# Four graph layers on one core: layers 1 to 3 add a step's four items to the accumulators as one window, and layer 2 sums gathered and edge rows in four instructions

## The chip, the cores and the metric

The kernel runs on one core of one Trainium2 chip. The metric is the time of one execution in microseconds of the device; a profile gives the span from the first to the last instruction of the same execution. In the rows PE is TensorE, PEld its weight loads, DVE VectorE, ACT ScalarE, POOL GpSimd and SP SyncE. A q behind a name is the engine's sequencer or its DMA issue.

## What is computed

Four graph layers run one after another over 6250 nodes of 128 features and 100,000 edges, whose destinations come sorted (and are uneven: many edges at low nodes). Each layer normalises x, applies relu, passes messages along the edges and adds the result to x. Cut to what matters:

```python
edge_index = jnp.stack([src, dst])
h = jnp.maximum(_layernorm(x, axis=-1), 0.0)
x = x + _L0_gnn_ref(h, edge_index, edge_weight, ...)
h = jnp.maximum(_layernorm(x, axis=-1), 0.0)
x = x + _L1_gnn_ref(h, edge_index, ...)
h = jnp.maximum(_layernorm(x, axis=-1), 0.0)
x = x + _L2_gnn_ref(h, edge_index, edge_attr_64, ...)
h = jnp.maximum(_layernorm(x, axis=-1), 0.0)
x = x + _L3_gnn_ref(h, node_vec1, src, dst, edge_attr_4, edge_attr_8, ...)
# layer 1
messages = relu(x @ W_msg.T + b_msg)
aggregated = segment_sum(messages[src], dst)
# layer 2
msg_in = concatenate([h[src], h[dst], e])
messages = (silu(msg_in @ w1 + b1) @ w2 + b2) * sigmoid(msg_in @ wg + bg)
agg = segment_sum(messages, dst) / maximum(degree, 1)
# layer 3: per edge, weights from 8 scalars through a small network,
# times the source's 32 scalars and 32 vectors, times 4 edge attributes
ns, nv = segment_sum(mid_scal, dst), segment_sum(mid_vec, dst)
```

## The kernel before

**Rows and items.** The 100,000 edges stand in 782 rows of 128 (`ROWS`). Nodes stand in 49 blocks of 128 (`NB`), and `NBT` is 50. An item is a row paired with a block that it has edges for; a row that spans two blocks gives two items. There are 832 items (`ITEMS`), in 208 steps of four (`QUADS`), and 196 quads of rows (`ROWS4`). Tables made on the chip tell for each item its block (`blk_row`), its row (`row_row`), and for each edge of it where the destination stands in the block (`rel_it`). Engines read four steps' entries of these tables into registers at once (`top`, a load of 16 registers) and address memory with them.

**A layer 1 to 3** has three stages: `node_tables` computes what is gathered per node and stores it as a table in DRAM, the edge stage (`edges1`, `edges2`, `edges3`) goes over the items, and `node_updates` turns the sums `acc` (one block of 128 nodes x 129, 128 or 256 values per node block) into the new x. All engines meet at a barrier behind each stage.

**The edge stages.** GpSimd gathers the 128 source rows of each edge row (line 759, indirect DMA, one instruction per row, or in layer 2 per item), up to eight quads ahead in layers 1 and 3 (`AHEAD`), four in layer 2. It waits for a semaphore that tells that a slot is free, `agg_done`, `eg_done` or `prod_done` of the layer, and takes its instructions in order. For each item VectorE writes a one-hot matrix of edges by nodes of the block (`onehot4`, line 1484, and `spread` in layer 2, line 1582; four items per instruction). TensorE multiplies it with the messages into PSUM, each item at its own place (lines 843, 952 and 990), and VectorE adds each of the four results to `acc` at the item's block: `add_item`, line 1497, four instructions per step, each waiting for the one before by `acc_done`, since two items can have the same block.

**Layer 2** is a pipeline over nine steps: VectorE sums the gathered 256 values per edge and the edge product that an earlier stage left in DRAM (line 1618, both operands in SBUF, 128x1024), TensorE transposes the one-hots and multiplies them with the destination's values (lines 914 and 925), VectorE adds both (line 1598, its first operand in PSUM), ScalarE applies Silu and Tanh, TensorE multiplies with w2, VectorE multiplies with the gate (line 1609), and TensorE sums (line 952). Each engine goes through its steps in the order of `body`; on VectorE that is the two additions, add 0, the gate product, add 1, the sum of gathered and edge rows, add 2, the one-hots of the next step, add 3.

**Layer 3** computes on VectorE the products of weights and gathered values (lines 1657, 1663, first operand in PSUM) and then, with both operands in SBUF, lines 1675, 1679, 1681 and 1684. ScalarE scales into `msg3` (lines 1194 and 1198) and TensorE sums (line 990). The steps of rows end after quad 196, those of items after 208, here as in layer 1.

## Time and profile before

| | |
|---|---|
| median of 3 runs | 5305.25 us (5304.94 to 5318.56) |
| profiled execution | 5305.98 us, span 5304.3 us |
| granted TensorE clock, mean | 0.771 |
| busy | PE 4046.9 (76%), DVE 3445.2 (65%), POOL 3739.3 (70%), ACT 1880.8 (35%) us |
| edge stages by their gathers | layer 1 from 1833.3, layer 2 from 2972.7, layer 3 from 4209.1 us |
| last gather starts | 2831.3, 4083.1, 5216.9 us |

Shares of the span are means over stages with different limits, so the stages have to be read one by one. A gather's row on POOL is the time in which GpSimd works on the instruction, not the transfer. "Issue" as a releaser means that the engine waited for nothing that the profile shows. The clock is the share of full speed that was granted to TensorE.

### The profile page before, as it was taken

How to read it: one execution, taken by the hardware profiler on the slowest of the kernel's cores; microseconds unless marked ns; L12 is line 12 of the kernel's file. 1: busy time of each engine (PE TensorE's matmuls, PEld its weight loads, DVE VectorE, ACT ScalarE, POOL GpSimd, SP SyncE). 2: the span in 40 equal slices, each digit the busy share in tenths (PEclk: the TensorE clock that was granted, in tenths of full speed). 3: DMA queues.
4: the chain of work that ended last, by engine and by line, in shares of the span. 5: the costliest groups of instructions: out<-in, count | busy, mean ns of one | idle time of the engine just before them, and what ended most of it. 6: DMA issues, size and time to landing. Idle time of an engine off the chain costs nothing. (4 is left out here: it accounts for less than half of the span.)

```text
span 5304.3 us, 109574 instructions
## 1 busy us (share of the span) xinstructions
PE 4046.9 (76%) x21313; PEld 3103.8 (59%) x21314; DVE 3445.2 (65%) x11120; ACT 1880.8 (35%) x5384; POOL 3739.3 (70%) x3284
## 2 busy tenths in 40 slices
PE   2888888888884466666666899999998778777787
PEld 2666666666663344444445677777776555555556
DVE  6665555565553633333335788888887688888886
ACT  3322222222221122222222443434333455555553
POOL 1888888888885377777773477777776277777772
PEclk8555555555555678888888999999999888888889
DMA  5666565665656266666663566666665233323332
GB/s 175 103 90 92 90 92 90 92 90 89 93 89 124 64 179 178 180 180 180 180 180 101 158 201 197 199 199 197 195 199 167 74 57 56 56 56 56 56 56 58
DMA packets 937554, 658.88 MB, mean 124 GB/s; under 512 B 402828, under 2 KB 878955, under 8 KB 934290
## 3 DMA queue, kind: packets, MB, share of 16 engines
q0 software_dynamic: 212176, 281.46, 26.2%
q1 hardware_dynamic: 722294, 372.22, 26.2%
q10 hardware_dynamic: 2812, 2.00, 0.2%
q8 instruction: 118, 1.93, 0.2%
q14 instruction: 154, 1.26, 0.1%
HBM read 462.32 MB, written 224.57 MB: 129 GB/s over the span
## 5 line engine op out<-in xcount | busy, mean ns | idle before, releaser
L727 POOL DMA_INDIRECT sums<-work,idx x832 | 1285.5, 1545 | 323.6 <-issue 180.6
L1497 DVE TENSOR_TENSOR x_and_big<-psum,x_and_big 128x129 f32 (+2 forms) x2496 | 825.9, 331 | 707.0 <-PE psum L843 488.6
L759 POOL DMA_INDIRECT G<-table,src_it x832 | 858.1, 1031 | 324.2 <-issue 253.2
L759 POOL DMA_INDIRECT G<-table,work x782 | 770.7, 986 | 269.9 <-issue 234.7
L759 POOL DMA_INDIRECT x_and_big<-table,work x782 | 761.1, 973 | 272.9 <-issue 237.4
L896 PE MATMUL psum<-work 128*128 128x128 f32 x1664 | 629.5, 481 | 189.5 <-DVE work L1544 166.2
L1144 ACT ACTIVATE work<-psum,work 128x128 f32<-128x128 f32 x832 | 305.4, 367 | 1068.6 <-PE psum L888 1068.3
L896 PEld LDWEIGHTS psum<-work 128*128 128x128 f32 x1664 | 413.2, 308 | 377.4 <-DVE work L1544 373.3
L843 PE MATMUL psum<-x_and_big,oh 128*128 x1664 | 325.8, 356 | 372.3 <-DMA x_and_big<-table,work 263.0
L990 PE MATMUL psum<-x_and_big,oh 128*128 x1664 | 505.6, 458 | 128.4 <-DVE x_and_big L1684 117.8
L888 PE MATMUL psum<-x_and_big,work 128*128 x1664 | 590.4, 458 | 0.0
L843 PEld LDWEIGHTS psum<-x_and_big,oh 128*128 128x128 f32 x1664 | 277.5, 252 | 462.9 <-issue 462.9
L1536 DVE TENSOR_SCALAR work<-G,src_it 128x128 f32<-128x128 int32 x832 | 270.5, 325 | 394.0 <-PE psum L896 387.5
L990 PEld LDWEIGHTS psum<-x_and_big,oh 128*128 128x128 f32 x1664 | 359.8, 227 | 215.2 <-issue 161.6
L888 PEld LDWEIGHTS psum<-x_and_big,work 128*128 128x128 f32 x1664 | 413.3, 308 | 33.4 <-issue 9.3
L880 PE MATMUL psum<-ident,oh 128*128 128x128 f32 x832 | 366.2, 440 | 86.8 <-issue 31.8
L1167 ACT ACTIVATE work<-work 128x512 f32<-128x512 f32 x208 | 131.2, 631 | 658.4 <-DVE work L1598 658.4
L925 PE MATMUL psum<-x_and_big 128*128 x2496 | 345.1, 281 | 20.5 <-DVE work L1598 20.2
L1544 DVE COPY work<-psum 128x128 f32<-128x128 f32 x832 | 242.7, 292 | 179.1 <-DMA sums<-work,idx 175.3
L1618 DVE TENSOR_TENSOR work<-work,G 128x1024 f32<-128x1024 f32 x208 | 254.6, 1224 | 139.8 <-DMA G<-table,src_it 136.9
L1194 ACT ACTIVATE x_and_big<-work 128x64 f32<-128x64 f32 x784 | 208.6, 336 | 368.9 <-DVE work L1663 368.9
L1484 DVE TENSOR_TENSOR oh<-iota,rel_it 128x512 f32<-128x512 f32 x416 | 284.9, 685 | 82.9 <-issue 78.6
(240 smaller groups left out, 7284.9 us busy)
## 6 DMA issues: line engine op xcount, KB each, us to landing
work<-e_pre SPq DMA_DIRECT2D x832, 128.0 KB
e_pre<-work SPq DMA_DIRECT2D x196, 512.0 KB
G<-e_meta SPq DMA_DIRECT2D x832, 64.0 KB, 3.1
work<-e_a SPq DMA_DIRECT2D x195, 128.0 KB
e_a<-in_edge_attr_dram SPq DMA_DIRECT2D x51, 488.0 KB
sums<-work,idx POOLq DMA_INDIRECT x832
G<-table,src_it POOLq DMA_INDIRECT x832
sums<-x_and_big POOLq DMA_DIRECT2D x4, 3264.0 KB
```

Source lines behind the costliest of these rows:

```text
L727: pool.indirect_dma_start(sums[k % COPIES], bass.IndirectOffsetOnAxis(ap=idx[:, k:k + 1], axis=0), z_out[:, k, :], None, compute_op=ALU.ad ...
L759: pool.indirect_dma_start(to, None, tab, bass.IndirectOffsetOnAxis(ap=of[:, n:n + 1], axis=0)).then_inc(quad_in[n // 4 % AHEAD], 16)
L843: mm = t.matmul(bank[2 * o + j // 2][:, j % 2 * wid:(j % 2 + 1) * wid], oh[:, (k - 1) % 4 * 4 + j, :], at(G1, slot), start=True, stop=True)
L880: t.transpose(bank[s % 2][:, 0:P], oh[:, s, :], ident[:]).then_inc(ph["t_done"], 1)
L888: t.matmul(bank[2 + s % 2][:, 0:P], ohT[:, s % 4, :], at(Tz, b), start=True, stop=True).then_inc(ph["row_done"], 1)
L896: t.matmul(bank[4 + s % 2][:, 0:P], same[:, s % 4, :], scaled[:, s % 4, :], start=True, stop=True).then_inc(ph["sum_done"], 1)
L925: mm = t.matmul(pre_bank(half)[:, j % 2 * 256:j % 2 * 256 + 256], ohT2[:, (k - 1) % 2, j, :], Qp[:, bass.ds(b, 1), piece * 256:(piece + 1) ...
L990: mm = t.matmul(bank[4 + k % 2 * 2 + j // 2][:, j % 2 * 256:j % 2 * 256 + 256], oh[:, k % 4 * 4 + j, :], at(msg3, slot), start=True, stop= ...
L1144: a.activation(scaled[:, s % 4, :], bank[2 + s % 2][:, 0:P], ACT.Copy, scale=w_it[:, bass.ds(n - 4, 1)]).then_inc(ph["w_done"], 1)
L1484: v.tensor_tensor(oh[:, k % 4 * 4:k % 4 * 4 + 4, :], iota[:].unsqueeze(1).broadcast_to([P, 4, P]), rel_it[:, bass.ds(q * 4, 4)].unsqueeze( ...
L1497: v.tensor_tensor(to, ps, to, ALU.add).then_inc(EDGE[layer]["acc_done"], 1)
L1536: v.tensor_scalar(same[:, s % 4, :], src_b[:, s, :], src_it[:, bass.ds(n - 1, 1)], None, ALU.is_equal).then_inc(ph["same_ready"], 1)
```

## The change

- `add_window` takes the place of `add_item`: one instruction per step adds a window of four consecutive blocks in PSUM to `acc[b : b + 4]`, where b is the block of the step's first item. TensorE writes item j not at place j but at the slot (block of item j minus b), 0 to 3, which it loads from a new table `slot_row` (a second register load per four steps), and sums items of one block in PSUM.
- So slots have to be zero before: in layer 1 by two matmuls with zeros (one row, 258 columns), in layers 2 and 3 by a ScalarE copy of a zero into slots 1 to 3 (128x384 and 128x768), announced by `zero_done`; slot 0 is overwritten by the first item.
- Layer 2's sum of gathered and edge rows is four instructions of 128x256 in place of one of 128x1024.
- Around it: `acc` has three more blocks, `KEEP` falls from 22 to 16 (six more blocks of X are put aside during layer 3), the block plan takes at least one item per block, `slot_row` is computed at setup, and two semaphores are merged.

```diff
-BIGW = NBT * 512
+ACCB = NBT + 3
+BIGW = NBT * 512 + 3 * 128
-KEEP = (NBT * (D + L3W) - RING3 * L3W) // D
+KEEP = (NBT * D + (NBT - 3) * L3W - RING3 * L3W) // D
...
+        win1 = [psum[:, i * 1024:(i + 1) * 1024].rearrange("p (s f) -> p s f", f=256)[:, :, 0:129] for i in range(2)]
+        win2 = [bank[6 + i].rearrange("p (s f) -> p s f", f=P) for i in range(2)]
+        win3 = [psum[:, (4 + 2 * i) * 512:(6 + 2 * i) * 512].rearrange("p (s f) -> p s f", f=256) for i in range(2)]
...
+            def window(win, j, reg):
+                return win[:, 0, :] if j == 0 else at(win, pe.snap(reg, min_val=0, max_val=3))
...
 def edges1():   # TensorE
                     pe.load(regs, row_row[0:1, bass.ds(item + (LEAD - 4), RING)])
+                    pe.load(slots, slot_row[0:1, bass.ds(item + (LEAD - 4), RING)])
...
-                            pe.wait_ge(ph["acc_done"], 4 * q - 8)
+                            pe.wait_ge(ph["acc_done"], q - 2)
                         pe.wait_ge(ph["oh_ready"], q)
+                        for lo in (0, 2):
+                            t.matmul(win1[o][:, lo:lo + 2, :], zeros_b[0:1, :],
+                                     ones_b[0:1, 0:1].unsqueeze(2).broadcast_to([1, 2, wid]), start=True, stop=True)
                         for j in range(4):
-                            mm = t.matmul(bank[2 * o + j // 2][:, j % 2 * wid:(j % 2 + 1) * wid], oh[:, (k - 1) % 4 * 4 + j, :],
-                                          at(G1, slot), start=True, stop=True)
+                            mm = t.matmul(window(win1[o], j, slots[k % 4 * 4 + j]), oh[:, (k - 1) % 4 * 4 + j, :],
+                                          at(G1, slot), start=False, stop=True, skip_group_check=True)
...
 def edges2():   # TensorE; edges3 alike, with win3 and msg3
-                        if item(8):
-                            pe.wait_ge(ph["acc_done"], 4 * q - 28)
+                        pe.wait_ge(zero_done, q - 5)
                         pe.wait_ge(ph["msg_done"], q - 5)
                         for j in range(4):
-                            mm = t.matmul(bank[6 + (k - 6) % 2][:, j * P:(j + 1) * P], oh2(k - 6)[:, j, :],
-                                          msg2[:, (k - 6) % 3, j, :], start=True, stop=True)
+                            mm = t.matmul(window(win2[(k - 6) % 2], j, slots[k % 4 * 4 + j]), oh2(k - 6)[:, j, :],
+                                          msg2[:, (k - 6) % 3, j, :], start=(j == 0), stop=True, skip_group_check=True)
...
 def edges2():   # ScalarE, ahead of the Silu
+                    if item(6):
+                        if item(8):
+                            act.wait_ge(ph["acc_done"], q - 7)
+                        a.activation(win2[(k - 6) % 2][:, 1:4, :], nothing(3, P), ACT.Copy).then_inc(zero_done, 1)
...
 def edges3():   # ScalarE, first in the step
+                    if item(4):
+                        if item(6):
+                            act.wait_ge(ph["acc_done"], q - 5)
+                        a.activation(win3[k % 2][:, 1:4, :], nothing(3, L3W), ACT.Copy).then_inc(zero_done, 1)
...
+            link(v.tensor_scalar(D_[:, 0:NB], D_[:, 0:NB], 1.0, None, ALU.max))
...
-            def add_item(layer, reg, ps, before):
+            def add_window(layer, reg, win, landed_quads, before):
                 b = dve.snap(reg, min_val=0, max_val=NB)
-                to = at(acc[layer], b)
+                to = acc[layer][:, bass.ds(b, 4), :]
+                dve.wait_ge(EDGE[layer]["agg_done"], landed_quads)
                 if before is not None:
                     dve.wait_ge(EDGE[layer]["acc_done"], before)
-                v.tensor_tensor(to, ps, to, ALU.add).then_inc(EDGE[layer]["acc_done"], 1)
+                v.tensor_tensor(to, win, to, ALU.add).then_inc(EDGE[layer]["acc_done"], 1)
...
 def edges2():   # VectorE
-                        to = E2[:, (k - 1) % 2, :, :].rearrange("p j f -> p (j f)")
-                        v.tensor_tensor(to, to, G[:, (k - 1) % 4 * 4:(k - 1) % 4 * 4 + 4, :].rearrange("p j f -> p (j f)"),
-                                        ALU.add).then_inc(ph["eg_done"], 1)
-                    if item(7):
-                        add(2)
+                        for j in range(4):
+                            to = E2[:, (k - 1) % 2, j, :]
+                            last = v.tensor_tensor(to, to, G[:, (k - 1) % 4 * 4 + j, :], ALU.add)
+                        last.then_inc(ph["eg_done"], 1)
```

How the order moves. First VectorE in layer 2's steps, before; ISA rows compute an address, L1598 are the two additions, L1618 the sum of gathered and edge rows, L1582 the next one-hots, L1497 the adds to `acc`:

```order
L1598 TENSOR_TENSOR work<-psum,work 128x512 x2
L1497 ISA
L1497 TENSOR_TENSOR x_and_big<-psum,x_and_big 128x128
L1609 SCALAR_TENSOR_TENSOR work<-x_and_big,psum 128x512
L1497 ISA
L1497 TENSOR_TENSOR x_and_big<-psum,x_and_big 128x128
L1618 TENSOR_TENSOR work<-work,G 128x1024
L1497 ISA
L1497 TENSOR_TENSOR x_and_big<-psum,x_and_big 128x128
L1582 TENSOR_TENSOR oh<-iota,rel_it 128x512
```

And the same place after the change (L1627 are the two additions, L1531 the window, L1637 the gate product, L1645 the four sums, L1614 the one-hots):

```order
L1627 TENSOR_TENSOR work<-psum,work 128x512 x2
L1531 ISA
L1531 TENSOR_TENSOR x_and_big<-psum,x_and_big 128x512
L1637 SCALAR_TENSOR_TENSOR work<-x_and_big,psum 128x512
L1645 TENSOR_TENSOR work<-work,G 128x256 x4
```

The adds that stood between the other instructions are gone, and the four sums and the one-hots follow one another.

Second, TensorE in layer 1 at a step that begins with a register load, before (L843 sums by one-hot, L842 computes the slot's address, L851 and L861 make the edge products for layer 2):

```order
L861 MATMUL psum<-We,work 128x256 x4
L830 TENSOR_LOAD row_row
L842 ISA
L843 MATMUL psum<-x_and_big,oh 128x129
L842 ISA
L843 MATMUL psum<-x_and_big,oh 128x129
L842 ISA
```

and after (L876 is L861, L858 is L843, L854 the two zeroing matmuls):

```order
L876 MATMUL psum<-We,work 128x256 x4
L841 TENSOR_LOAD item_rows
L842 TENSOR_LOAD item_rows
L854 MATMUL psum<-ones_b,zeros_b 128x2x129 x2
L857 ISA
L858 MATMUL psum<-x_and_big,oh 128x129
L857 ISA
L858 ISA
L858 MATMUL psum<-x_and_big,oh 128x129
```

A second load, the zeroing and one more address per item stand ahead of the sums.

Third, VectorE in layer 3, before (L1484 one-hots, L1675 to L1684 with both operands in SBUF):

```order
L1484 TENSOR_TENSOR oh<-iota,rel_it 128x512
L1674 ISA
L1675 TENSOR_TENSOR work<-work 128x256
L1493 ISA
L1497 ISA
L1497 TENSOR_TENSOR x_and_big<-psum,x_and_big 128x256
L1679 TENSOR_TENSOR x_and_big<-work 128x4x64
```

and after (L1517, L1690 and L1692 are L1484, L1675 and L1679):

```order
L1517 TENSOR_TENSOR oh<-iota,rel_it 128x512
L1689 ISA
L1690 TENSOR_TENSOR work<-work 128x256
L1692 TENSOR_TENSOR x_and_big<-work 128x4x64
L1693 REGISTER_ALU
L1694 TENSOR_TENSOR work<-work 128x128
```

The add stands at the step's start, and these instructions follow one another.

## Rows read from the trace of the kernel before

**Rows 1.** Windows by stage: gathers of layer 1, of layer 2, of layer 3.
```profile
core 0: us, PE busy (x) PEld busy (x) DVE busy (x) ACT busy (x) POOL busy (x), PEclk, DMA share, GB/s
1833.00:2833.00 1000.00, 634.45 (x3501) 481.46 (x3502) 351.25 (x973) 285.29 (x583) 761.07 (x782) 0.81 0.61 179
...
2972.00:4085.00 1113.00, 1005.35 (x7599) 817.61 (x7599) 909.28 (x1838) 441.67 (x827) 858.14 (x832) 0.98 0.67 198
...
4209.00:5218.00 1009.00, 798.65 (x4084) 580.95 (x4084) 864.34 (x2324) 529.05 (x1945) 770.67 (x782) 0.85 0.30 56
```

**Rows 2.** Line 759, gathers: duration ns min/median/max, first and last start us; who waited.
```profile
L759 POOL DMA_INDIRECT G<-table,src_it x832: 942/946/1995, 2972.7 to 4083.1; - x167
L759 POOL DMA_INDIRECT x_and_big<-table,work x782: 940/944/1458, 1833.3 to 2831.3; - x196
L759 POOL DMA_INDIRECT G<-table,work x782: 940/944/1466, 4209.1 to 5216.9; - x196
...
  DVE work L1618: 136.9, 142
```

**Rows 3.** Groups of the page, section 5: busy us, mean ns, idle before and releaser.
```profile
L759 POOL DMA_INDIRECT G<-table,src_it x832 | 858.1, 1031 | 324.2 <-issue 253.2
L759 POOL DMA_INDIRECT G<-table,work x782 | 770.7, 986 | 269.9 <-issue 234.7
L759 POOL DMA_INDIRECT x_and_big<-table,work x782 | 761.1, 973 | 272.9 <-issue 237.4
...
L1618 DVE TENSOR_TENSOR work<-work,G 128x1024 f32<-128x1024 f32 x208 | 254.6, 1224 | 139.8 <-DMA G<-table,src_it 136.9
```

**Rows 4.** Timeline, edges 2, one quad: start us, us, engine line op.
```profile
3663.78 0.94 POOL L759 DMA_INDIRECT G<-table,src_it  x1 [0.30 <-issue]
...
3664.16 1.23 DVE L1618 TENSOR_TENSOR work<-work,G 128x1024 f32<-128x1024 f32 x1 [0.81 <-DMA G<-table,src_it]
...
3665.02 1.18 POOL L759 DMA_INDIRECT G<-table,src_it  x1 [0.30 <-issue]
...
3666.30 1.28 DVE L1598 TENSOR_TENSOR work<-psum,work 128x512 f32<-128x512 f32 x2
3666.50 0.96 POOL L759 DMA_INDIRECT G<-table,src_it  x1 [0.30 <-issue]
```

**Rows 5.** Timeline, edges 3: two instructions with both inputs in SBUF, back to back.
```profile
4701.57 0.68 DVE L1484 TENSOR_TENSOR oh<-iota,rel_it 128x512 f32<-128x512 f32 x1
4701.98 1.09 POOL L759 DMA_INDIRECT G<-table,work  x1 [0.30 <-issue]
...
4702.17 0.41 DVE L1675 TENSOR_TENSOR work<-work 128x256 f32<-128x256 f32 x1
```

**Rows 6.** Groups by form: adds to acc, ScalarE's copies, the nearest zeroing matmul.
```profile
L1497 DVE TENSOR_TENSOR x_and_big<-psum,x_and_big 128x128 f32 x832 | 234.8, 282 | 14.6 <-PE psum L952 11.1 <-DVE x_and_big L1497 2.9
...
L1162 ACT ACTIVATE x_and_big<-psum 128x512 f32<-128x512 f32 x208 | 122.3, 588 | 13.1 <-PE psum L935 13.0
...
L942 PE MATMUL psum<-bias,ones_b 3*128 3x512 bf16 x208 | 80.7, 388 | 3.6 <-DVE work L1609 3.6
```

**Rows 7.** Timeline, tail of edges 1: first and last one-hot (ten steps apart), TensorE.
```profile
2835.26 0.69 DVE L1484 TENSOR_TENSOR oh<-iota,rel_it 128x512 f32<-128x512 f32 x1
...
2853.62 1.16 PE L843 MATMUL psum<-x_and_big,oh 128*128 x8 [0.46 <-DVE x_and_big L1497]
...
2861.33 0.68 DVE L1484 TENSOR_TENSOR oh<-iota,rel_it 128x512 f32<-128x512 f32 x1
```

**Rows 8.** Line 905, TensorE's register loads from the block table.
```profile
L905 PEldq TENSOR_LOAD <-blk_row x53: 1102/1107/1121, 2972.5 to 4080.3; - x53
```

**Rows 9.** Timeline, tail of edges 3: first and last one-hot (nine steps apart), TensorE.
```profile
5228.08 0.68 DVE L1484 TENSOR_TENSOR oh<-iota,rel_it 128x512 f32<-128x512 f32 x1
...
5244.02 1.99 PE L990 MATMUL psum<-x_and_big,oh 128*128 x8 [1.12 <-DVE x_and_big L1497]
...
5253.86 0.68 DVE L1484 TENSOR_TENSOR oh<-iota,rel_it 128x512 f32<-128x512 f32 x1
```

More of the change, by code:

```diff
@@ L823, in node_tables @@
                 barrier(pe)
+            slots = [pe.alloc_register(f"slot_{k}") for k in range(RING)]
+            def window(win, j, reg):
+                return win[:, 0, :] if j == 0 else at(win, pe.snap(reg, min_val=0, max_val=3))
             def edges1():
@@ L905, in top @@
                     pe.load(regs, blk_row[0:1, bass.ds(item + (LEAD - 4), RING)])
+                    pe.load(slots, slot_row[0:1, bass.ds(item + (LEAD - 24), RING)])
                 def body(q, k, row, item):
@@ L964, in top @@
                     pe.load(regs, row_row[0:1, bass.ds(item + (LEAD - 16), RING)])
+                    pe.load(slots, slot_row[0:1, bass.ds(item + (LEAD - 16), RING)])
                 def body(q, k, row, item):
@@ L1511, in body @@
                     if live(2):
[L1512 to L1514 removed]
+                        add_window(1, regs[k % 4 * 4], win1[k % 2], q - 1, q - 2 if live(3) else None)
                 quad_steps(dve, 2, top, body, 4)
@@ L1665, in body @@
                         last.then_inc(ph["prod_done"], 1)
-                    if item(5):
-                        add(2)
                     if item(1):
```

78 lines of the change are left out of this document (32 added, 46 removed).

## The prediction

> **What bounds the kernel now.** I read the windows by stage first. Layers 1, 2 and 3 spend 1000, 1113 and 1009 us in the stages in which rows are gathered, and no compute engine is full there: VectorE is busy for 351, 909 and 864 us, TensorE for 634, 1005 and 799 us at a mean granted clock of 0.81, 0.98 and 0.85 of full speed, that is at 2.4 GHz with stretches at 1.2 GHz between [rows 1]. Then GpSimd's line. It starts 782, 832 and 782 gathers, and the first and last start divided by their number give one per 1.28, 1.34 and 1.29 us [rows 2]. The gather itself takes 0.94 us (median) and the engine's idle time before it is almost all "issue", about 0.30 us each time: it waits for no one [rows 2, 3]. So the gathers' cadence, four per step of four items, is the bound: 4 x 1.246 = 4.98 us a step if none is stretched. They are stretched: the means are 973, 1031 and 986 ns against medians of 944, 946 and 944, and maxima go to 1995 [rows 2, 3]. The difference times the count is (973 - 944) x 782 = 23 us in layer 1, (1031 - 946) x 832 = 71 us in layer 2, (986 - 944) x 782 = 33 us in layer 3.
>
> The timeline shows what stretches them. A gather that starts at 3665.02, inside L1618's 3664.16 to 3665.39, takes 1.18 and ends at 3666.20, which is 0.81 after L1618's end; an undisturbed one takes 0.94, so it needs something of VectorE's at 0.13 after its start and gets it when L1618 ends [rows 4]. L1618 reads both inputs from SBUF. The gather at 3666.50 has this moment inside L1598, whose first input is in PSUM, and takes 0.96: no stretch [rows 4]. In layer 3 the one-hot L1484 (both inputs in SBUF) holds a gather of 4701.98 until 4702.25; the gather ends 0.82 later although L1675, again with two inputs in SBUF, has run since 4702.17 [rows 5].
>
> **The change part by part.** *Four sums instead of one (layer 2).* L1618's 1.22 us [rows 3] becomes four of 256 elements. L1675 has that form, 0.41 long, and starts 0.08 before its predecessor ends [rows 5], so the pieces end at about 0.41, 0.75, 1.08 and 1.42 after the first starts, and the spread (0.68) follows until about 2.02. VectorE pays 0.2 us a step for it, off the path. By [rows 5] a waiting gather is let in at the first of these ends. In the typical quad the last gather's data arrives about 1.95 us after it ends and releases L1618 (idle 0.81 for the DMA), and the next gather but one asks at 3665.02 + 0.13, 0.99 after L1618's start [rows 4]. It waits 0.24 now and about 0.1 to the third end then; its successor asks 1.23 later, behind the spread's end. VectorE waits for the DMA in 142 of 208 steps [rows 2]; in the others it is late and the request falls anywhere: then 0.33 (half the squares of the pieces and the spread over 1.246, 0.39, less what one hit spares the next). With 70% of steps typical: 0.7 x 0.12 + 0.3 x 0.33 = 0.18 us a step, 38 us, and 4 more because TensorE recovers more slowly (below). 71 - 42 = **29 us gained**. Bounds: all 71, and -10 if requests fall evenly (0.39 x 208 = 81).
>
> *Adds by window.* Layer 2 replaces four adds of 0.282 [rows 6] by one of 512 elements, 0.68 as L1598's [rows 4]; VectorE has less work, but it isn't the bound, so nothing is gained while gathers run. The wide adds hold VectorE longer in one piece, yet their first input is in PSUM, as L1598's: no stretch. What moves is the one-hot, L1484, 0.68 long [rows 5]. In layer 1 it comes earlier after its matmuls, since four spaced adds become one. If requests fell evenly, 0.68 / 1.246 of the steps would be hit for 0.34 us: 0.19 us x 196 = 37 us, where 23 are seen; the present phase is a lucky one. I take 31, **8 lost**; bounds -23 (never hit) to +14. In layer 3 the adds that stood between the five instructions with two SBUF inputs (0.68, twice 0.41, twice 0.28) are gone, and even arrival would cost 0.39 x 196 = 76 us against 33 seen; I take 42, nearer to the row than to the even case, **9 lost**, bounds -33 to +43.
>
> *Tails.* Rows fill 196 quads and items 208, so layers 1 and 3 have about 13 steps after the last gather, paced by VectorE and TensorE. In layer 1 ten steps take 26.07 us, 2.6 each [rows 7]. Then VectorE needs 0.69 + 0.69 and a quarter of its register load; TensorE 1.16 for the four matmuls [rows 7], about 0.3 for two zeroing matmuls (L942, 512 bf16 columns at 0.39, is the nearest; bounds 0.2 to 0.6 [rows 6]) and a quarter of two register loads of 1.10 [rows 8]: 2.0 a step, 13 x 0.6 = **8 gained**. In layer 3 nine steps take 25.78, 2.86 each [rows 9]; then the loop over two windows is 1.99 for TensorE [rows 9], 1.22 for an add of 1024 elements (as L1618), ScalarE's zeros of 768 elements at 1.5 times L1162's 0.59 [rows 6], 0.9, and four hand-overs of 0.1: 4.5 / 2 = 2.25, with the second load 2.4. 13 x 0.46 = **6 gained**, and 1 in layer 2's drain.
>
> *ScalarE's zeros* while gathers run: 384 elements, about 0.45 us, in layer 2, where ScalarE is busy 442 of 1113 us, and 0.9 in layer 3, where it is busy 529 of 1009 [rows 1]. Behind them on its queue stand the Silu of layer 2, which waits for VectorE anyway, and the transposed attributes of layer 3; the matmuls that wait for the zeros are summed one step later. Nothing, while a step has 2 us to spare. *A second register load* on TensorE per four steps, 1.10 us [rows 8]: in layer 2 TensorE idles 108 of 1113 us and 52 loads are 57: hidden, with little left. *Setup*: a maximum, two subtractions and a drained wait, some 0.7 each, **3 lost** (0 to 5). *Six more blocks of X* are put aside before layer 3 and brought back: the copy goes out ahead of stores that wait for ScalarE, and the reload lands before block 16 is reached: nothing.
>
> The sum: -29 + 8 + 9 - 8 - 6 - 1 + 3 = -24. The profiled execution took 5305.98 (span 5304.3), which is 0.7 over the median of 5305.25, so it is used as it stands: 5306 - 24 = **5282 us**.
>
> **A rule against the change.** L1618 starts at 3664.16 inside the gather of 3663.78 to 3664.72 and takes its usual 1.23 [rows 4]: a gather under way does not hold VectorE up. The Trainium skill (SBUF — State Buffer, "Who interferes with whom") says that whoever of the two starts first has the shared ports for its whole instruction and the other blocks fully; by that, pieces behind an admitted gather would wait for its end. The trace does not agree for the present form.
>
> **The rivals.**
> (a) *A gather let in between the pieces stops the rest.* Pieces left over wait 0.81 [rows 4], VectorE's step grows from 909 / 208 = 4.37 to about 5.2 with its loads, the pace of now: layer 2 gains nothing, 5306 + 8 + 9 - 15 + 3 = 5311. Against: [rows 4]. 5%. The skill's rule above is this one.
> (b) *The four pieces don't let go between them*, since each starts before the last ends. A request at 0.97 then waits until 1.42 and not 1.22: 0.2 x 208 = 42 lost where 29 were to be gained, 5282 + 71 = 5353, slower. It decides from the point at which a gather asking in piece 1 ends more than 0.45 + 0.81 after asking. Against: [rows 5]. The change would then not do what it says. 5%.
> (c) *TensorE becomes the bound*, in layer 3: 799 busy, 2 x 49 loads x 1.10 = 108 and register work of some 29 make 936 of 1009 us [rows 1, 8]. It decides if the granted clock falls below 0.78 there, from the present 0.85; at 0.72 the 799 become 943, the stage 1080 in place of 1018 and the total 5344. 4%.
> (d) *Phases turn out evenly*: layer 2 keeps 50 us of stretch, layer 1 37, layer 3 53: -21 + 14 + 20 - 12 = 5307. For: the phase is set by arrivals that vary. 16%.
> (e) *Phases stay as good or better*: layers 1 and 3 lose nothing, layer 2 keeps 30 and tails give 20: 5306 - 41 - 20 = 5245. 18%.
> The forecast has 52%, with its own range of 5265 to 5297.
>
> **How the numbers follow.** A measurement of this kernel tells 0.3%, 16 us, from no change: faster is below 5290. That takes some 80% of the forecast's 52% and nearly all of (e): 0.59. Slower is above 5321: (b), most of (c), a fifth of (d): 0.12. The rest, 0.29, is the same. The range runs from 5240, a little under (e), to 5314, over (a) and (d), and leaves out (b), (c) and the bounds of all three layers at once.
>
> **What would show it.** Right: the mean of layer 2's gathers falls from 1031 to about 996, with no maximum above 1.6 us; those of layers 1 and 3 rise to about 984 and 998; GpSimd still waits only for issue; tails of about 27 and 41 us after the last gather. Wrong: the four pieces longer than 0.45 each (a), gathers ending 0.81 after the fourth piece only (b), GpSimd waiting for a step's release in layer 3 (c).

## The result, and the profile after

| | before | changed |
|---|---|---|
| median | 5306.8 us (8 runs, 5299.5 to 5318.8) | 5264.0 us (8 runs, 5256.5 to 5274.3) |
| ratio | | 0.9917, 95% interval 0.9905 to 0.9930 |
| profiled span | 5304.3 us | 5271.6 us |
| layer 1: gathers / tail | 999.1 / 35.8 us | 997.5 / 36.2 us |
| layer 2: gathers / tail | 1111.3 / 23.1 us | 1075.5 / 21.5 us |
| layer 3: gathers / tail | 1008.7 / 47.2 us | 1005.4 / 44.6 us |
| first scatter of layer 0 | 137.5 us | 148.5 us |

43 us faster; 24 were forecast. "Gathers" runs from the first gather's start to the last one's end, "tail" from there to the end of the last add to `acc`. The kernel needs 137 to 151 us to its first scatter, by the chip it runs on; that is most of why the two profiles differ by 33 us and not by 43.

The page's groups of the changed kernel, then one answer for the gathers' line (min/median/max in ns), answer to [rows 2, 3]:

```profile
L764 POOL DMA_INDIRECT G<-table,src_it x832 | 822.3, 988 | 324.7 <-issue 250.8
L764 POOL DMA_INDIRECT G<-table,work x782 | 767.4, 981 | 270.2 <-issue 238.0
L764 POOL DMA_INDIRECT x_and_big<-table,work x782 | 759.4, 971 | 274.7 <-issue 232.3
...
L1645 DVE TENSOR_TENSOR work<-work,G 128x256 f32<-128x256 f32 x832 | 297.6, 419 | 85.9 <-DMA G<-table,src_it 84.7
```

```profile
L764 POOL DMA_INDIRECT G<-table,src_it x832: 942/946/1322, 2983.3 to 4057.9; - x167
...
  DVE work L1645: 2.4, 8
```

Layer 2's gathers went from a mean of 1031 to 988 ns with a maximum of 1.32 in place of 1.99; GpSimd still waits for issue, and for the sums in 2.4 us of 1075. The timeline of the changed kernel shows a gather let in between pieces, as [rows 5] promised:

```profile
3584.74 1.09 DVE L1645 TENSOR_TENSOR work<-work,G 128x256 f32<-128x256 f32 x3
3585.74 0.68 DVE L1614 TENSOR_TENSOR x_and_big<-iota,rel_it 128x512 f32<-128x512 f32 x1
```

```profile
3585.24 1.06 POOL L764 DMA_INDIRECT G<-table,src_it  x1 [0.30 <-issue]
```

It asks at 3585.24 + 0.13, in a piece, and ends at 3586.30, which is 0.82 after that piece's end (3585.48; the three pieces of the row follow at 0.33 us each), although one more piece and the one-hots run on without a gap.

The windows of the three stages, the answer to [rows 1]:

```profile
core 0: us, PE busy (x) PEld busy (x) DVE busy (x) ACT busy (x) POOL busy (x), PEclk, DMA share, GB/s
1846.30:2843.70 997.40, 719.36 (x3884) 508.40 (x3884) 257.15 (x391) 284.38 (x582) 759.35 (x782) 0.80 0.63 179
2983.30:4058.80 1075.50, 969.15 (x7588) 818.63 (x7588) 912.85 (x1855) 539.28 (x1030) 822.29 (x832) 0.97 0.70 204
4183.40:5188.80 1005.40, 806.66 (x4087) 589.71 (x4088) 837.87 (x1751) 665.59 (x2139) 767.36 (x782) 0.84 0.31 56
```

VectorE has less to do in layers 1 and 3 and as much in layer 2; TensorE in layer 3 kept its clock (0.84), so it did not become the bound.

### The profile page after: what moved, and what is told of

Same layout as the page of the kernel before. It is cut to its first block and busy times, and to the rows that moved or that the text cites. A ratio compares the mean times of both kernels' runs of the same rounds, so it can differ in the third digit from the quotient of the medians.

```text
span 5271.6 us, 108440 instructions
## 1 busy us (share of the span) xinstructions
PE 4093.7 (78%) x21729; PEld 3133.5 (59%) x21730; DVE 3309.8 (63%) x9875; ACT 2128.3 (40%) x5800; POOL 3699.3 (70%) x3285
## 5 line engine op out<-in xcount | busy, mean ns | idle before, releaser
L1531 DVE TENSOR_TENSOR x_and_big<-psum,x_and_big 128x516 f32 (+2 forms) x624 | 541.9, 868 | 833.2 <-PE psum L858 674.1
L764 POOL DMA_INDIRECT G<-table,src_it x832 | 822.3, 988 | 324.7 <-issue 250.8
L1005 PE MATMUL psum<-x_and_big,oh 128*128 x1664 | 523.0, 471 | 133.1 <-ACT psum L1206 127.4
L1005 PEld LDWEIGHTS psum<-x_and_big,oh 128*128 128x128 f32 x1664 | 374.1, 236 | 216.7 <-issue 156.2
L1645 DVE TENSOR_TENSOR work<-work,G 128x256 f32<-128x256 f32 x832 | 297.6, 419 | 85.9 <-DMA G<-table,src_it 84.7
L1517 DVE TENSOR_TENSOR oh<-iota,rel_it 128x512 f32<-128x512 f32 x416 | 284.1, 684 | 92.6 <-issue 90.3
L941 PE MATMUL psum<-x_and_big 128*128 x2496 | 330.7, 281 | 1.2 <-DVE work L1627 1.1
L858 PE MATMUL psum<-x_and_big,oh 128*128 x1664 | 330.3, 357 | 0.0
L858 PEld LDWEIGHTS psum<-x_and_big,oh 128*128 128x128 f32 x1664 | 279.9, 246 | 55.3 <-issue 54.8
L854 PE MATMUL psum<-ones_b,zeros_b 1*128 1x258 bf16 x416 | 91.7, 305 | 276.3 <-DMA x_and_big<-table,work 250.5
```

What stands on the lines that cost most here:

```text
L764: pool.indirect_dma_start(to, None, tab, bass.IndirectOffsetOnAxis(ap=of[:, n:n + 1], axis=0)).then_inc(quad_in[n // 4 % AHEAD], 16)
L858: mm = t.matmul(window(win1[o], j, slots[k % 4 * 4 + j]), oh[:, (k - 1) % 4 * 4 + j, :], at(G1, slot), start=False, stop=True, skip_group_ ...
L941: mm = t.matmul(pre_bank(half)[:, j % 2 * 256:j % 2 * 256 + 256], ohT2[:, (k - 1) % 2, j, :], Qp[:, bass.ds(b, 1), piece * 256:(piece + 1) ...
L1005: mm = t.matmul(window(win3[k % 2], j, slots[k % 4 * 4 + j]), oh[:, k % 4 * 4 + j, :], at(msg3, slot), start=(j == 0), stop=True, skip_gro ...
L1517: v.tensor_tensor(oh[:, k % 4 * 4:k % 4 * 4 + 4, :], iota[:].unsqueeze(1).broadcast_to([P, 4, P]), rel_it[:, bass.ds(q * 4, 4)].unsqueeze( ...
L1531: v.tensor_tensor(to, win, to, ALU.add).then_inc(EDGE[layer]["acc_done"], 1)
```

## The experiments

Each was timed beside the kernel before on the same chip (its median there was 5304 to 5313 us). Ratios are to the kernel before. The changed kernel was timed on another occasion, so a difference to it is given by the medians and, in brackets, by the ratios; the two disagree by up to 8 us. The edits are shown shortened. "Held" below is counted from each gather's row against VectorE's: it asks 0.13 us after its start, and it was let in 0.82 before its end.

**1. The split alone** (the kernel before, with the four sums).

```diff
-v.tensor_tensor(to, to, G[... four items ...], ALU.add)
+for j in range(4):
+    v.tensor_tensor(E2[:, (k - 1) % 2, j, :], E2[:, (k - 1) % 2, j, :], G[:, (k - 1) % 4 * 4 + j, :], ALU.add)
```

> The kernel before with one edit: layer 2's sum of gathered and edge rows as four instructions of 128x256. Theory A (the gain of the change is the split, which lets a waiting gather in between the pieces): the mean of layer 2's gathers falls from 1031 to about 990 ns, the maximum from 1995 to under 1.4 us, layer 2's stage from 1111 to about 1076 us, and layers 1 and 3 stay at means of about 973 and 986 ns; the time is 33 to 38 us under the kernel before, about 5271. Theory B (the windows make room on VectorE, whose adds fall from four to one, and this is what lets the gathers through): the mean stays above 1015 and the time is within 12 us of the kernel before. Theory C (the pieces need the windows' free time on VectorE, since they cost it 0.2 us a step): gain of 10 to 25 us, with VectorE's step late in more than the 66 of 208 steps of before.

Measured: 5276.0 us, ratio 0.9950 (0.9937 to 0.9963), 28 us gained. Layer 2's stage is 1082.5 us; layer 1 is at 999.2. Its gathers:

```profile
L759 POOL DMA_INDIRECT G<-table,src_it x832: 942/946/1737, 2969.8 to 4051.3; - x167
```

The split gives the forecast 29 us by itself, less than the 33 to 38 expected of this run. And the maximum of 1.74 is not what theory A said: 11 gathers that asked in the second piece were let in after the fourth and not after the second. So the forecast's case (b), pieces that don't let go between them, is no fiction; it befell 11 of 134 gathers that waited here, and none of 174 in the changed kernel's profile. 11 x 0.66 = 7 us, the difference between the two stages (1082.5 and 1075.5). Other profiles of the changed kernel's layer 2 are not free of it: in experiments 5, 10 and 11, which leave that layer alone, one, two and two gathers asked in the first piece and got in only at the one-hots' end, as here in experiment 5:

```profile
3898.84 1.43 DVE L1648 TENSOR_TENSOR work<-work,G 128x256 f32<-128x256 f32 x4
3898.91 2.78 POOL L764 DMA_INDIRECT G<-table,src_it  x1 [0.30 <-issue]
3900.18 0.69 DVE L1617 TENSOR_TENSOR x_and_big<-iota,rel_it 128x512 f32<-128x512 f32 x1
```

**2. The windows alone** (the changed kernel with the sum in one instruction).

```diff
-for j in range(4):
-    to = E2[:, (k - 1) % 2, j, :]
-    last = v.tensor_tensor(to, to, G[:, (k - 1) % 4 * 4 + j, :], ALU.add)
+v.tensor_tensor(to, to, G[... four items ...], ALU.add)
```

> The changed kernel with one edit undone: layer 2's sum of gathered and edge rows is one instruction of 128x1024 again. Theory A (the gain is the split): the mean of layer 2's gathers is back at 1025 to 1035 ns with maxima near 2 us, its stage at about 1111 us; layers 1 and 3 keep their means of 971 and 981 ns; the time is 32 to 40 us above the changed kernel, about 5300, and within 10 us of the kernel before, on either side. Theory B (the gain comes from the windows): within 12 us of the changed kernel, so about 5270. The prediction's own terms for the windows (+8, +9, -8, -6, +3) would put it 6 us above the kernel before; the changed kernel's profile (-2, -3, 0, -3 in these places) would put it 0 to 8 us below.

Measured: 5313.2 us, ratio 1.0013 (1.0004 to 1.0021): 7 to 9 us slower than before, 49 (51) above the changed kernel. Layer 2's stage is 1135.9 us, longer than the 1111.3 of before. The gathers, and VectorE's wait for them (us, times, longest):

```profile
L764 POOL DMA_INDIRECT G<-table,src_it x832 | 882.7, 1061 | 325.1 <-issue 253.2
...
DVE work L1644 <- DMA G<-table,src_it: 209.3, 154, 7.0
```

The sum meets about as many gathers as before (some 200), but each waits 0.46 us on the mean and not 0.35: VectorE, with one add in place of four, stands waiting for the DMA in 154 steps instead of 142, for 209 us instead of 137, and starts the long sum sooner after the data. So with less work on VectorE the gathers became slower; that the sum's earlier start is what did it is read from these rows and was not tried by itself. The parts don't add: -28 and +9 apart, -43 together.

**3. Two pieces.**

```diff
-for j in range(4):
+for j in range(2):   # two items each, 128x512
```

> The changed kernel with layer 2's sum of gathered and edge rows in two instructions of 128x512 instead of four of 128x256. Theory A (a gather waits to the end of the piece that it meets, so the stretch goes with the length of the piece): a piece of some 0.65 us in place of 0.35 to 0.42; the stretch by these sums, 71 us with one piece of 1.23 and 23 with four, comes to 35 to 45, the mean of layer 2's gathers to 1000 to 1010 ns, the maximum to about 1.6 us, and the time to 12 to 20 us above the changed kernel. Rival (only the number of openings counts, and the first opening does nearly all, since a gather asks about 0.98 after the sum's start): within 6 us of the changed kernel.

Measured: 5266.7 us, ratio 0.9928 (0.9915 to 0.9941), no different from the changed kernel's. Layer 2's stage is 1083.5 us, mean 998, maximum 1.47. The stage is 8 longer, less than theory A's 12 to 20: most of the gain is one opening in the middle of the sum.

**4. Every one-hot in four** instructions of 128x128 (layers 1, 2 and 3).

```diff
-v.tensor_tensor(oh[:, k % 4 * 4:k % 4 * 4 + 4, :], iota 4 times, rel_it of four items, ALU.is_equal)
+for j in range(4):
+    v.tensor_tensor(oh[:, k % 4 * 4 + j, :], iota[:], rel_it of item j, ALU.is_equal)
```

> The changed kernel with every one-hot of layers 1, 2 and 3 (four items in one instruction of 128x512, about 0.68 us, all from SBUF) as four instructions of 128x128. Theory A (a gather waits only for the instruction that it meets, whatever it computes, as long as it reads both inputs from SBUF): a piece is some 0.2 us, so a hit costs at most 0.1 to 0.2. In the changed kernel the one-hots hold gathers for 21.6 us in layer 1, 7.5 in layer 3 and 11.8 in layer 2, 41 us in all; two thirds to four fifths of it goes: layer 1's mean falls from 971 to about 952 ns, layer 3's from 981 to about 975, layer 2's from 988 to about 980, and the time is 22 to 34 us below the changed kernel, near 5237. Against it stands VectorE's own cost, three more starts of some 0.07 to 0.15 us a step, off the path except in the tails of layers 1 and 3, 26 steps x 0.3 = 8 at most. Rival (the quick succession of short pieces doesn't open a place for the gather, as the pieces overlap by 0.08 and are 0.2 long): no fall of layer 1's mean, and the time the same or up to 8 us longer.

Measured: 5280.8 us, ratio 0.9965 (0.9953 to 0.9977): 17 (25) slower than the changed kernel, where 22 to 34 less were expected. Layer 1 did as theory A says: stage 980.9, mean 950, maximum 1.07. What it gave was lost twice. In layer 2 (stage 1097.5, mean 1015) sums and one-hots now form a train of eight instructions without a gap, and 19 gathers were held through what was left of it, 1.9 to 3.0 us each:

```profile
3757.06 0.69 DVE L1639 SCALAR_TENSOR_TENSOR work<-x_and_big,psum 128x512 f32<-128x512 f32 x1
3757.66 1.44 DVE L1647 TENSOR_TENSOR work<-work,G 128x256 f32<-128x256 f32 x4
3759.00 0.91 DVE L1616 TENSOR_TENSOR oh<-iota,rel_it 128x128 f32<-128x128 f32 x4
3759.81 1.30 DVE L1629 TENSOR_TENSOR work<-psum,work 128x512 f32<-128x512 f32 x2
```

```profile
3757.74 2.99 POOL L764 DMA_INDIRECT G<-table,src_it  x1 [0.30 <-issue]
```

The gather ends at 3760.73; less 0.82 that is 3759.91, the end of the last one-hot, where L1629, which reads PSUM, goes on. In layer 3 the gathers took 996.0 us, 9 less, which is within what profiles with equal code differ by (995.2 to 1006.7), but the tail grew from 44.6 to 65.3 us. There VectorE pays 0.2 us a step more and falls behind: its first product of a quad starts 1.6 us after the quad's gathers in step 28 and 25 us after in step 182 (1.6 to 3.0 from step 14 on in the changed kernel). VectorE no longer waits for the gathers, 1.1 us in place of 48.1:

```profile
DVE work L1678 <- DMA G<-table,work: 1.1, 4, 0.4
```

Gathers that run eight quads ahead hide such a backlog until they end; then it is all tail. A stage measured by its gathers alone would not have shown this loss.

**5. Layer 1's one-hots alone in four.**

```diff
+n = 1 if ph is EDGE[1] else 4
+for j in range(0, 4, n):   # n items per instruction
```

> The changed kernel with the one-hots of layer 1 alone as four instructions of 128x128; layers 2 and 3 keep them as one of 128x512. Theory A (a train of short instructions costs only where VectorE is near its limit or where a gather is held through the whole train; in layer 1 it is neither, since VectorE is idle for three quarters of the time): layer 1's gathers as in the run with all one-hots in four, a stage of 981 us in place of 990 to 998 and a mean near 950 ns; layers 2 and 3 as in the changed kernel, 1075 and 1000 to 1005 us with a tail of 43 to 45; the time 10 to 16 us below the changed kernel, about 5250. Rival (what layer 1 gains is lost again behind it, because later stages fall into other phases): within 5 us of the changed kernel.

Measured: 5248.5 us, ratio 0.9879 (0.9863 to 0.9894), 15 (20) better than the changed kernel. Stages 982.4, 1074.5, 1001.5, as theory A says. Where VectorE has slack and the train is no longer than these four, short pieces are pure gain.

**6. One-hots with one tensor input.**

```diff
-v.tensor_tensor(oh[..., j, :], iota[:], rel_it of item j, ALU.is_equal)
+v.tensor_scalar(oh[..., j, :], iota[:], rel_it of item j, None, ALU.is_equal)
```

> The changed kernel with every one-hot as four instructions of 128x128 that compare iota with one scalar per partition, in place of a tensor of two inputs. Theory A (only instructions with two tensors from SBUF hold a gather): no gather of layer 1 is stretched by a one-hot, its mean falls to 945 to 948 ns; in layer 2 a train of sums ends, as to the gather, where the one-hots begin, so no gather is held for 2 us as in the run with all one-hots in four (19 there, 35 us); layer 2's stage at 1060 to 1070 us. If an instruction is some 0.2 us and starts every 0.13 to 0.2, VectorE's step in layer 3 is no longer than in the changed kernel by more than 0.2 us; then the tail of layer 3 is between 45 and 65 us. Time 5225 to 5255. Rival (any instruction of VectorE from SBUF holds a gather): layer 1's mean near 950 to 955, layer 2 above 1085 us and the time as in the run with all one-hots in four, near 5280.

Measured: 5293.9 us, ratio 0.9961 (0.9948 to 0.9975). The three groups of gathers:

```profile
L764 POOL DMA_INDIRECT G<-table,src_it x832 | 833.6, 1002 | 324.7 <-issue 251.1
L764 POOL DMA_INDIRECT G<-table,work x782 | 795.0, 1017 | 270.8 <-issue 234.3
L764 POOL DMA_INDIRECT x_and_big<-table,work x782 | 740.3, 947 | 274.3 <-issue 228.3
```

Layer 1's mean of 947 is what theory A forecast, yet such an instruction does hold a gather, if briefly. One that asks in its last 0.08 us waits to its end:

```profile
2039.63 0.87 DVE L1518 TENSOR_SCALAR oh<-iota,rel_it 128x128 f32<-128x128 f32 x4
2040.27 1.04 POOL L764 DMA_INDIRECT x_and_big<-table,work  x1 [0.30 <-issue]
```

The gather asks at 2040.40 and ends at 2041.31, 0.81 after the last one-hot's end (2040.50). Of some 130 gathers of layer 1 that asked inside such an instruction, 36 took over 0.97 us, up to 1.04; of 132 that asked inside the window add, whose first input is in PSUM, none took over 0.952. The Trainium skill (SBUF — State Buffer, "Who interferes with whom") says that a VectorE instruction with at most one SBUF input, outside its two-port modes, does not contend with GpSimd. No row tells in which mode these ran, so the trace doesn't settle that rule; it shows that a single tensor from SBUF is no guarantee. The time came out 39 us above the expected range. In layer 2, 46 gathers that met a sum were let in only at the end of the last sum, that is where the one-hots begin (maximum 1.73). In layer 3, 69 gathers waited through all of L1692 to L1696 that was left, the stage took 1033.0 us. Making one instruction nearly harmless changed how often the next train lets gathers in, a thing that no theory of mine had.

**7. Eight pieces** of 128x128 in layer 2.

```diff
-for j in range(4):
+for j in range(8):   # half an item each
```

> The changed kernel with layer 2's sum in eight instructions of 128x128. Theory A (a gather waits to the end of the piece that it meets): pieces of 0.2 to 0.3 us cost a hit 0.1 less than four pieces do, 220 hits x 0.05 = 11 us less stretch, but VectorE pays four more starts, 0.35 us a step, and waits for the gathers less often; the time is 0 to 10 us below the changed kernel. Rival (longer trains of pieces that follow each other without a gap hold single gathers through the whole train, as the three first trains did when their start overlapped the instruction before by 0.09 us, and the train is now 1.7 us and more): a few gathers of 2 to 3 us, layer 2's stage 10 to 40 us longer and the time likewise.

Measured: 5306.9 us, ratio 0.9987 (0.9978 to 0.9996), 43 (37) above the changed kernel: the rival's case, with layer 2's stage at 1123.3 us, 48 longer. 33 gathers were held to the train's end:

```profile
L764 POOL DMA_INDIRECT G<-table,src_it x832: 942/946/3063, 2977.0 to 4099.4; - x167
```

**8. The train of eight cut by the window add.**

```diff
 for j in range(8):
+    if j == 4 and item(7):
+        add_window(2, ...)      # moved here from behind the two additions
```

> The run with eight pieces of 128x128, with layer 2's window add (first input in PSUM) moved from behind the two additions to between the fourth and the fifth piece. With eight pieces 33 gathers were held not to the end of the piece that they met but through the whole train, up to 3.06 us, and ended 0.82 after the last two-input SBUF instruction that was followed by one with an input in PSUM; layer 2's stage took 1123 us. Theory A (a held gather is let in at the first place where VectorE goes on with an instruction that reads PSUM): no gather is held beyond the fourth piece if it asks in the first half; the maximum falls from 3.06 to about 2.2 us (an eighth piece and the spread behind the fifth), and layer 2's stage to 1085 to 1105 us, the time 18 to 38 us below the run with eight pieces. Rival (what held them was only the length of time in which VectorE never paused): the maxima stay near 3 us and the stage above 1115.

Measured: 5336.7 us, ratio 1.0053 (1.0040 to 1.0067), stage 1149.6 us. Both theories miss. As A says, no gather is held across an instruction that reads PSUM: the maximum falls from 3.06 to 1.72. But behind the window add the remaining train of four pieces and the one-hots hold nearly every gather to its end, 101 of 122:

```profile
3279.21 0.88 DVE L1645 TENSOR_TENSOR work<-work,G 128x128 f32<-128x128 f32 x4
3279.81 1.71 POOL L764 DMA_INDIRECT G<-table,src_it  x1 [0.30 <-issue]
3280.02 0.68 DVE L1614 TENSOR_TENSOR oh<-iota,rel_it 128x512 f32<-128x512 f32 x1
3280.62 1.27 DVE L1627 TENSOR_TENSOR work<-psum,work 128x512 f32<-128x512 f32 x2
```

The gather ends at 3281.52, 0.82 after L1614's end.

**9. Layer 2's one-hots ahead of the gate product, in four** (on top of 5).

```diff
 add_window(2, ...)
+spread(q + 1, k + 1)            # four instructions, moved here from the step's end
 v.scalar_tensor_tensor(out=msg2[...], ...)
```

> The version with the one-hots of layer 1 in four, with one more edit in layer 2: the next step's one-hots in four instructions of 128x128, placed between the window add and the gate product, which both read PSUM, in place of behind the four sums. Theory A (trains of instructions with two SBUF inputs hold gathers; cut by ones that read PSUM they do not): the one-hots' 11 us of stretch in layer 2 fall to about 3, no gather above 1.4 us, layer 2's stage at 1062 to 1070 us in place of 1074.5 and the time 4 to 12 us below the version with layer 1 alone, near 5240. Rival (short one-hots cost layer 2 wherever they stand, as 0.2 us more of VectorE's time a step or by another phase of the sums): layer 2's stage at 1074 us or above and the time the same or longer.

Measured: 5270.6 us, ratio 0.9923 (0.9909 to 0.9936), 22 (23) above experiment 5; stage 1106.5 us. The one-hots' own stretch is 9 us where 3 were expected and 11 stood before, and the four sums, whose code is untouched, cost 56 us where they cost 23: 76 gathers were held to a train's end. The rival holds, by the second of its two reasons, another phase of the sums; its first, VectorE's extra time, is not what the rows show.

**10. Layer 1 without the zeroing matmuls.**

```diff
-for lo in (0, 2):
-    t.matmul(win1[o][:, lo:lo + 2, :], zeros_b[0:1, :], ...)
```

> The changed kernel without the two zeroing matmuls of each step of layer 1: the slots are not cleared, so layer 1's sums are not the reference's; all else is in place. In the changed kernel the tail of layer 1 took 36 us where 27 were forecast, and the trace has TensorE at the half clock through much of it, with 0.61 us for a zeroing matmul and 2.09 for the four of a step. Theory A (TensorE sets the tail, and the zeroing takes back what the window adds give): each step of the tail is 0.4 to 0.6 us shorter, the tail 29 to 31 us in place of 33 to 36, the time 4 to 8 us below the changed kernel; the gathers of layer 1 stay at 990 to 998 us. Rival (VectorE, or the hand-over between the two, sets the tail): tail within 2 us of before, and the time the same.

Measured: 5263.7 us, ratio 0.9904 (0.9889 to 0.9919), the changed kernel's. Tail 34.6 us at a granted clock of 0.80: the rival. TensorE is busy for 24.5 us of it and no longer for 30.3, and only waits more.

**11. ... and without the second register load in layer 1.** With the slots gone, so is the computing of their addresses.

```diff
-pe.load(slots, slot_row[...])
-mm = t.matmul(window(win1[o], j, slots[k % 4 * 4 + j]), ...)
+mm = t.matmul(win1[o][:, j, :], ...)
```

> The changed kernel without the zeroing matmuls of layer 1 and without TensorE's second register load there: item j goes to slot j, so layer 1's sums are not the reference's. Without the zeroing alone the tail took 34.6 us, within the spread of 32.3 to 36.5 of five profiles with it. Theory A (the two loads of 1.28 us per four steps, which stall TensorE and then let its clock fall, set the tail): tail 28 to 31 us. Rival (VectorE's own load and the hand-over from add to sum set it, at half clock for TensorE anyway): 32 us or more. Layers 2 and 3 as in the changed kernel; the time 3 to 8 us below it or the same.

Measured: 5260.4 us, ratio 0.9905 (0.9890 to 0.9920), tail 23.7 us: theory A, and more than it said. TensorE in the tail, the changed kernel first, then this one, in which L854 is the line of the sums:

```profile
2845.07 1.13 PE L876 MATMUL psum<-We,work 64*128 64x256 f32 x8
2848.34 0.38 PE L854 MATMUL psum<-ones_b,zeros_b 1*128 1x258 bf16 x2 [2.14 <-issue]
2848.65 1.31 PE L858 MATMUL psum<-x_and_big,oh 128*128 x8
2849.89 2.08 PE L876 MATMUL psum<-We,work 64*128 64x256 f32 x8
2851.90 0.61 PE L854 MATMUL psum<-ones_b,zeros_b 1*128 1x258 bf16 x2
```

```profile
2847.81 1.20 PE L854 MATMUL psum<-x_and_big,oh 128*128 x8 [0.15 <-DVE x_and_big L1527]
2850.27 1.16 PE L854 MATMUL psum<-x_and_big,oh 128*128 x8 [1.25 <-issue]
```

Two loads stop TensorE for 2.14 us, and soon behind that pause the same eight matmuls take 2.08 in place of 1.13: 1.2 GHz in place of 2.4. Here one load stops it for 1.25, and it stays at 2.4. The windows of the two tails:

```profile
2843.70:2879.90 36.20, 30.26 (x158) 22.71 (x156) 16.73 (x26) 3.49 (x7) 0.05 (x1) 0.76 0.14 46
```

```profile
2840.20:2864.00 23.80, 17.54 (x126) 14.40 (x124) 15.70 (x25) 2.56 (x5) 0.04 (x1) 1.00 0.22 69
```

Against experiment 10 two things are gone at once, the load and the address computing, and against the changed kernel the zeroing too. Experiment 12 takes the load alone.

**12. Experiment 5 with row and slot in one number**, so that TensorE loads once in layers 1 and 3 (the output is complete again).

```diff
+v.scalar_tensor_tensor(out=slot_row[...], in0=part, scalar=1024.0, in1=rows, op0=ALU.mult, op1=ALU.add)
-pe.load(regs, row_row[...])
-pe.load(slots, slot_row[...])
+pe.load(regs, slot_row[...])
+pe.snap(pe.snap(reg, min_val=0, max_val=4095) // 1024, min_val=0, max_val=3)
```

> The version with layer 1's one-hots in four, with TensorE's second register load taken away in layers 1 and 3: row and slot stand in one number (1024 x slot + row), which TensorE loads once per four steps and takes apart in registers; nothing else changes and the output stays the reference's. Theory A (what held the tail of layer 1 at 32 to 36 us was the second load of 1.28 us, which stalls TensorE and lets its clock fall; without it and without the zeroing the tail was 23.7 us at full clock): tail of layer 1 25 to 30 us with a granted clock above 0.9 there, tail of layer 3 38 to 43 in place of 42.7, the gathers' stages as they were (982, 1075, 1001, each within 6), the time 6 to 12 us below the version without this edit, near 5240. Rival (four more register operations per item on TensorE's queue stall it as the load did, or the tail of 23.7 was owed to the missing zeroing): tail of layer 1 at 32 us or more, and the time the same or longer.

Measured: 5227.8 us, ratio 0.9843 (0.9829 to 0.9856): 1.6% under the kernel before and the fastest of all. Its tails of layers 1 and 3, then experiment 5's of layer 1, which has the second load and otherwise the same code but for the registers:

```profile
2827.90:2857.80 29.90, 27.64 (x158) 20.23 (x156) 18.15 (x59) 2.55 (x5) 0.00 (x0) 0.83 0.17 54
5158.50:5199.50 41.00, 31.53 (x128) 23.17 (x128) 30.42 (x42) 15.61 (x30) 0.03 (x1) 0.96 0.01 2
```

```profile
2828.90:2861.20 32.30, 27.29 (x157) 20.19 (x156) 18.22 (x58) 2.55 (x5) 0.00 (x0) 0.83 0.16 51
```

29.9 us is at the edge of theory A's range, and the clock is not the 0.9 that it wanted but 0.83, as in experiment 5. All nine profiles with two loads and the zeroing have tails of 32.3 to 36.5 us at clocks of 0.75 to 0.84. So the second load alone is worth 2 to 7 us here, and without it the clock is no higher than in the best of them; the 11 us between experiments 10 and 11 came with the zeroing away too, and what part of them the slots' addresses have no run tells. The profile explains 10 us of the 20 against experiment 5; its own execution was the slowest of five (5239.5), and the rest stays unassigned.

## Why the prediction came out as it did

*Four sums, -29.* Right mechanism, size off: -28.8 alone, -35.8 in the change. The largest step that the working lacked is that the parts are not independent. It let the window adds change nothing in layer 2; experiment 2 shows that there, with the long sum left whole, they cost 25 us of stretch, and that the split takes out that too (1135.9 to 1075.5). The weighing of typical against late quads (0.7 x 0.12 + 0.3 x 0.33, 38 us left with 4 for TensorE) came out at 42 for 35 measured ((988 - 946) x 832).

*Rival (b)*, put at 5%, is true of single gathers: 11 of 134 in experiment 1, 33 of 152 in 7, 101 of 122 in 8. [rows 5] was one event, and the argument against (b) rested on it. It did not decide the change's own time: 0 of 174 in its profile, and at most 2 in the other profiles of this code, where a maximum of 2.78 us goes against the forecast's "no maximum above 1.6 us".

*The Trainium skill's rule (rival a; SBUF — State Buffer, "Who interferes with whom").* The pieces took 419 ns each on the mean and 476 at most, so none waited for the end of a gather under way; on that the trace does not agree. But the forecast's "a gather under way does not hold VectorE up" is too wide. In the kernel before, six of the 208 L1618 took 1.24 to 1.30 us in place of 1.225. They are those in which a gather asked 0.12 to 0.174 us after L1618's start and was let in at once; one that asked at 0.176 waited to the end. One of each:

```profile
4007.43 1.29 DVE L1618 TENSOR_TENSOR work<-work,G 128x1024 f32<-128x1024 f32 x1 [0.40 <-DMA G<-table,src_it]
4007.46 0.95 POOL L759 DMA_INDIRECT G<-table,src_it  x1 [0.30 <-issue]
...
3256.95 1.23 DVE L1618 TENSOR_TENSOR work<-work,G 128x1024 f32<-128x1024 f32 x1 [0.39 <-DMA G<-table,src_it]
3256.99 2.00 POOL L759 DMA_INDIRECT G<-table,src_it  x1 [0.30 <-issue]
```

So here too the first to come goes first, but VectorE pays at most 0.08 us for it where a gather pays over 1.

*One-hots of layers 1 and 3, +8 and +9.* The loss did not come; in layer 1 the sign was wrong. Over the profiles that have this code, layer 1's stage is 990.5 to 997.5 in five (mean 994.3) against 999.1 and 999.2 with the old adds, -5 (998.8 and 999.0 in the two without the zeroing); layer 3's is 995.2 to 1006.7 in eight (mean 1002.8) against 1008.7 and 1005.2, -4. The argument "the present phase is a lucky one" had no row behind it. In layer 3 the -4 is within the spread of single profiles. There VectorE's first product of a quad starts up to 9 us after the quad's gathers in the old form and up to 3 in the new; but that this steadier pace spares hits is not borne out, since in experiment 1, with the old adds, it starts up to 11 us late and the gathers' mean is 981 ns as in the changed kernel.

*Tail of layer 1, -8.* The clearest miss: -1 (33.5 to 36.5 in five profiles against 35.8 and 35.4). The step that failed is TensorE's 2.0 us, with four matmuls at 1.16 [rows 7] and "a quarter of two register loads". 1.16 is a row at full clock; in the changed kernel's tail the granted clock is 0.76, and at 1.2 GHz the four matmuls take 2.09 and the zeroing 0.61. What costs the clock is known in part only: without the zeroing the tail is 34.6 us at 0.80 (experiment 10), without the second load 29.9 at 0.83 (experiment 12, against 32.3 at 0.83 in experiment 5), and only with both gone, and the slots' addresses too, 23.7 at 1.00 (experiment 11). So the zeroing alone gives nothing clear, the load alone a part, and together they give 12.

*Tail of layer 3, -6:* -4.4 (eight profiles, mean 43.4, against 47.2 and 48.4). *Layer 2's drain, -1:* -2. *Setup, +3:* on one chip the first scatter starts at 138.8 to 140.0 in three profiles with the windows and at 136.8 without, +2.5. *ScalarE's zeros, nothing:* TensorE waits 127 us in layer 3 for the zeros by the trace, but GpSimd is not held up by it, and 1005 us is the gathers' own pace.

With the measured sizes the sum is -36 - 5 - 4 - 1 - 4 - 2 + 2.5 = -50, and the runs say -37 to -50. So the total lies in the stated range of 5240 to 5314, but 5264 is just outside the likeliest case's own 5265 to 5297, halfway between its 5282 and the 5245 of case (e), "phases stay as good or better", which the working had at 18% and whose description fits better. That the total stayed in the range, although the one-hots' terms were 26 us too dear, the split's 7 too small and that of layer 1's tail 7 too hopeful, is owed in part to the width of the range and in part to luck.

## What to carry to other kernels

Where GpSimd's gathers set the pace, cut a long VectorE instruction with two SBUF inputs into two or four pieces, not eight (experiments 1, 3, 7), and don't line up short ones behind each other without a gap. Setting them where VectorE has paused before is what the counts below speak for; no run tried it. Never price an edit by the waits of one profile alone: an edit that takes work off VectorE shifts every later meeting, so test each part with the others both present and absent. Where a stage runs ahead by several buffers, read its tail too, since a consumer that has become too slow shows only there. And price TensorE's steps at the clock that it will be granted there: after pauses the same matmuls took 2.08 us in place of 1.13.

## What the runs showed that was not expected

**A waiting gather is let in at the first boundary or at the end of the train, almost never between.** Counted over the twelve profiles with a split sum, in layer 2, for instructions with two SBUF inputs that follow each other without a gap: where VectorE had paused before the train, 955 of 980 waiting gathers got in at the end of the instruction that they met; where the train followed another instruction without a pause, 807 of 1095 did, and 288 waited to its end (up to 3.06 us). A gap cannot be the whole rule: in the changed kernel all 83 of the second kind got in. Nor can the time since the train's start: requests at 1.03 to 1.05 us were held in experiment 9 and let in in others. What decides stays open.

**Register loads.** Two loads behind each other take 1.27 and 1.28 us (medians) in layer 3 of the changed kernel, and one alone 1.11 (experiment 12), the 1.10 of [rows 8]. In layer 1 the medians are less regular: 1.47 with a second of 1.28 behind it, and alone 1.15 in experiment 12 but 1.52 in experiment 11.

**Repeatability.** Layer 2's stage came out at 1074.2 to 1075.5 us in four profiles of the same code and at 1080.9 in a fifth; layer 3's, also with equal code, varied from 995.2 to 1006.7. So a term below some 5 us needs several profiles, and single ones are no verdict on it.
